# Mixed modes in the order channel, part, ky, and x1 as the stationary operand of its column transform

## The chip, the cores and the metric

The kernel runs on one core of one Trainium2 chip. The metric is device time in microseconds, the median of several executions. One execution was also profiled; every row below is from that one.

## The reference

```python
x = x + depthwise_conv(group_norm(x), gauss 9x9, edge padding)      # x: 16 x 32 x 128 x 128, fp32
ft = rfft2(group_norm(x), norm="ortho")[:, :, :32, :32]             # 32 x 32 modes
modes = einsum("bixy,ioxy->boxy", ft, w_real + 1j * w_imag)
x = x + irfft2(modes padded with zeros, s=(128, 128), norm="ortho")
```

Both normalizations are over one channel of one image (32 groups of 32 channels).

## The kernel before

The program is written out engine by engine, with semaphores between them. It has four stages.

**Setup** (to about 30 us) builds the banded matrices of the Gaussian, which is separable.

**The image loop** runs over 16 images in 8 steps of 4 channels, 128 steps. In step s, TensorE does in this order: the first band product of step s (L539, four fp32 matmuls 128x128x128), the second band product of step s-1 (L553), the column transform of step s-3 (L575) and the turn of step s-4 (L582). ScalarE normalizes what L539 wrote (L724, four per step); VectorE adds L553's result to x (L955), which gives x1, takes statistics of x1 (L960) and of the x of the next image (L879). SP stores x1 and loads x for two images ahead (L408, L412). Some steps carry more: the means and variances of x (L497, L502) and of x1 (L597 in step 1 of the next image, L544 in step 3), and the mode products L513 of the image before, in steps 4 and 6. L544 waits for VectorE's squares (L894). In images 6 to 13 the mixing weights are converted to pairs of float16 (ScalarE L752, VectorE L1002). GpSimd splits each image's modes into two float16 parts; for the last image VectorE does it.

The column transform takes two channels at a time as the moving operand against the 64-column table fh. Its output has the mode on the partitions and the image column along the free dimension. ScalarE copies it to SBUF (L745, `turnable`), TensorE transposes it (L582), and ScalarE copies the result to `amode` (L741), whence L513 takes it as its stationary operand.

**The mixing stage** (about 487 to 571 us) has 8 groups g of 4 blocks k, 32 periods. TensorE mixes the channels (L628, 48 small matmuls), ScalarE writes the result's float16 high part to `o16` (L778), VectorE the low part (L1021, which waits for L778). When a group's four blocks are in `o16`, its turning product (L642) runs, two of its eight parts in each period of the next group; the last group's eight run after the last mix. ScalarE and VectorE place the results in `omode` (L783, L1028) in turn. VectorE's own list in a period is: fill the block-diagonal operand of the next mix (three L1014, two L1016), L1021, L1028.

**The output stage** does the inverse transforms (L666, L677) and adds to the output in DRAM by accumulating stores from GpSimd (L472).

`o16` and `xdiag` lie in the same memory as the image loop's buffers.

Of the kernel before, what the change touches and what calls it, by code (L numbers as in the profile page):

```python
# [25 lines left out]
P = 128  # L26
# [3 lines left out]
Q = 4  # L30
# [69 lines left out]
def build(nc, x, filt, w_re, w_im, tab32, tab16, tabb, out):  # L100

    with ExitStack() as ctx:
# [103 lines left out]
        take = carve()  # L206
        xdiag = take([2, 2, KYC, 3, KQ, B], F16)

        o16 = take([2, 2, MODES, C], F16)
        omode = take([C, G, 2 * KQ, B], F16)  # L210
        ocols = omode.rearrange("p o g q b -> p b (o g q)")

# [2 lines left out]
        stat_1 = sb("stat_1", [P, 2, C // 2, 6])  # L215
        dev = sb("dev", [P, 2, C])
        squared = sb("squared", [P, P])
        turnable = sb("turnable", [P, 2, W])
        mean_x = sb("mean_x", [P, 2, C])
        rstd_x = sb("rstd_x", [P, 2, C])  # L220
        bias_x = sb("bias_x", [P, 2, C])
# [46 lines left out]
        s_ym = sem("x1_norm_product")  # L268
        s_yq = sem("x1_std")
        s_f1 = sem("row_modes")  # L270
        s_fe = sem("row_modes_out")
        s_ft = sem("row_modes_turned")
        s_a = sem("row_modes_placed")
        s_f2 = sem("modes_product")
        s_m = sem("modes_out")
# [206 lines left out]
        def _(pe):  # L482
# [47 lines left out]
            def step(p, e, j, fast):  # L530
                b, s = 2 * p + e, NQ * (2 * p + e) + j
                if fast and exists(s, NSTEP):
                    if isinstance(s, int) and s == 0:
                        pe.wait_ge(s_ba, 2 * NB)
                    pe.wait_ge(s_x[NOCT * e + j // 2], 16 * (p + 1))
                    wait(pe, s_v, s - 1)
                    for q in range(Q):
                        c = Q * j + q
                        mm = pe.matmul(ps_1[j % 2][:, q * P:(q + 1) * P], xs[:, e, c, :], tband[:, 0, c, :],  # L539
                                       start=True, stop=True)  # L540
                    mm.then_inc(s_1, 1)
                if exists(b - 1, B) and j == 3:
                    pe.wait_ge(s_ys, YS * (b - 1) + 4)
                    pe.matmul(ps_f2[:, 192:192 + P], avg[:, :], squared[:, :], start=True, stop=True).then_inc(s_ym, 1)  # L544
                if exists(b + 1, B) and j == 6:
                    x_var(b + 1)
                if exists(s - 1, NSTEP):
                    k, jk = (j - 1) % 2, (j - 1) % NQ
                    wait(pe, s_x1, s - 2)
                    if fast:  # L550
                        pe.wait_ge(s_v, s)
                        for q in range(Q):
                            mm = pe.matmul(ps_2[k][:, q * W:(q + 1) * W], v[:, k, q, :],  # L553
                                           tband[:, 1, Q * jk + q, :], start=True, stop=True)
                    else:
                        pe.wait_ge(s_blk, 2 + s)
                        for i in range(NB):
                            nj = min(JB, P - i * JB)
                            wait(pe, s_v, NB * (s - 1) + i - 1)
                            pe.matmul(ps_1[i % 2][:, 0:nj * Q * KS], place_g[:, i, :],  # L560
                                      blk_g[:, 0:nj, :].rearrange("p j n -> p (j n)"),
                                      start=True, stop=True).then_inc(s_1, 1)
                        pe.wait_ge(s_v, NB * s)
                        pe.wait_ge(s_z, 6 * s)
                        for q in range(Q):
                            for d in range(KS):
                                mm = pe.matmul(ps_2[k][:, q * W:(q + 1) * W], tgen[:, q * KS + d, :],
                                               zpad[:, k, q, d:d + W], start=d == 0, stop=d == KS - 1)
                    mm.then_inc(s_2, 1)
                if exists(s - FL, NSTEP):  # L570
                    k = (j - FL) % 2
                    pe.wait_ge(s_x1, s - FL + 1)
                    wait(pe, s_a, s - FL - 1)
                    for a in range(2):
                        mm = pe.matmul(ps_f1[k][a * 2 * MODES:(a + 1) * 2 * MODES, 0:2 * W], fh,  # L575
                                       x1[:, (j - FL) % 4, 2 * a:2 * a + 2, :].rearrange("p q w -> p (q w)"), start=True, stop=True)
                    mm.then_inc(s_f1, 1)
                if exists(s - FL - 1, NSTEP):
                    k = (j - FL - 1) % 2
                    pe.wait_ge(s_fe, s - FL)  # L580
                    for i in range(2):
                        mm = pe.transpose(ps_f1[k][:, (2 + i) * P:(3 + i) * P], turnable[:, i, :], ident32)  # L582
                    mm.then_inc(s_ft, 1)
                pb, nb = b - 1, b + 1
                if isinstance(b, int) and b == WMAX:
                    if j == 0:
                        pe.wait_ge(s_wm, 1)
                        pe.wait_ge(s_xq, WMAX + 1)
                        pe.transpose(ps_st[0:1, 320:320 + P], wpart[:, B:B + 1], ident32).then_inc(s_wt, 1)
                    if j == 2:  # L590
                        pe.wait_ge(s_wm, 3)
                        pe.matmul(ps_st[:, 448:449], avg[0:1, :], wrow[0:1, 1:2], start=True, stop=True).then_inc(s_wt, 1)
                if exists(pb, B):
                    if j == 1:
                        pe.wait_ge(s_bn1, C // 2 * b)
                        wait(pe, s_m, 2 * b - 2)
                        pe.matmul(ps_f2[:, 0:C], avg[:, :],  # L597
                                  stat_1[:, 1 - e, :, :].rearrange("p c (two k) -> p k c two", two=2)[:, 1],
                                  start=True, stop=True).then_inc(s_ym, 1)
                    if j == 4:  # L600
                        pe.wait_ge(s_ys, YS * pb + 7)
                        f2(pb, 1 - e, 0)
                    if j == 6:
                        f2(pb, 1 - e, 1)
                if exists(nb, B):
                    if j == 4:
                        if isinstance(b, int) and b == WMAX:
                            pe.wait_ge(s_wm, 4)
                        x_mean(nb)
# [23 lines left out]
            def turn(g, i):  # L633

                if i == 0:
                    pe.wait_ge(s_ol, NK * g + NK)
                n = 8 * g + i
                wait(pe, s_oa if i % 2 == 0 else s_ov, (n - 4) // 2 + 1)
                for a in range(4):
                    lhs = o16[:, g % 2, :, :, 4 * i + a].rearrange("p t y -> p (t y)")  # L640
                    for r, how in enumerate((asis, turned)):
                        mm = pe.matmul(ps_tr[i % 4][r * 2 * MODES:(r + 1) * 2 * MODES, a * P:(a + 1) * P], lhs, how,  # L642
                                       start=True, stop=True)
                mm.then_inc(s_ot, 1)
# [52 lines left out]
        def _(act):  # L697
# [16 lines left out]
            def step(p, e, j, fast):  # L714
# [19 lines left out]
                if exists(s - FL - 1, NSTEP):  # L734
                    ej = e if j > FL else 1 - e
                    jj = (j - FL - 1) % NQ
                    act.wait_ge(s_ft, s - FL)
                    if jj == 0:
                        wait(act, s_f2, 2 * (b - 1))
                    src = ps_f1[(j - FL - 1) % 2][:, 2 * P:4 * P].rearrange("p (i a k) -> p k a i", i=2, a=2)  # L740
                    act.copy(amode[:, ej, :, Q * jj:Q * jj + Q].rearrange("p k (a i) -> p k a i", a=2), src).then_inc(s_a, 1)  # L741
                if exists(s - FL, NSTEP):
                    act.wait_ge(s_f1, s - FL + 1)
                    wait(act, s_ft, s - FL)
                    act.copy(turnable[:, :, :].rearrange("p i w -> p (i w)"), ps_f1[(j - FL) % 2][:, 0:2 * W]).then_inc(s_fe, 1)  # L745
                if exists(nb, B) and j == 6:
                    x_std(nb)
                if j % 2 == 0 and (not isinstance(b, int) or CONV <= b < CONV + NCH):
# [25 lines left out]
            def copy_high(g, k):  # L774
                m = NK * g + k
                act.wait_ge(s_mx, m + 1)
                wait(act, s_ot, 8 * (g - 1))
                act.copy(o16[:, g % 2, 0, k * KYC:(k + 1) * KYC, :].rearrange("p y o -> p (y o)"),  # L778
                         ps_mix[k][:, 0:KYC * C]).then_inc(s_oh, 1)

            def place(g, i):
                act.wait_ge(s_ot, 8 * g + i + 1)
# [50 lines left out]
        def _(dve):  # L833
# [184 lines left out]
            def low(g, k):  # L1018
                m = NK * g + k
                dve.wait_ge(s_oh, m + 1)  # L1020
                dve.tensor_tensor(o16[:, g % 2, 1, k * KYC:(k + 1) * KYC, :].rearrange("p y o -> p (y o)"),  # L1021
                                  ps_mix[k][:, 0:KYC * C],
                                  o16[:, g % 2, 0, k * KYC:(k + 1) * KYC, :].rearrange("p y o -> p (y o)"),
                                  ALU.subtract).then_inc(s_ol, 1)

            def place(g, i):
# [65 lines left out]
```

## Time and profile before

| what | value |
|---|---|
| median of 3 executions | 744.58 us (743.49 to 746.51) |
| profiled execution | 748.43 us, span 746.8 us |
| mean granted TensorE clock | 0.968 of 2.4 GHz |
| PE busy, share of the span | 665.7 us, 89% |
| PE weight loads | 562.8 us, 75% |
| DVE | 546.1 us, 73% |
| ACT | 466.3 us, 62% |
| POOL | 246.6 us, 33% |

The span reaches from the first to the last instruction of the profiled execution. PE is TensorE's matmuls, PEld its weight loads, which overlap them; DVE is VectorE, ACT ScalarE, POOL GpSimd. Busy shares are averages over stages with different limits. An fp32 matmul appears as two records, and so does its weight load. Ends of matmuls are modelled; the distance between the starts of weight loads is the surer measure.

### The profile page before, as it was taken

To read this page: it belongs to the slowest core of one execution; us is meant where nothing else is said; L and a number is where in the kernel's file an instruction comes from. 1 tells how busy PE (TensorE), PEld (TensorE's weight loads), DVE (VectorE), ACT (ScalarE), POOL (GpSimd) and SP (SyncE) were. 2 spreads that over 40 slices of the span, in tenths; PEclk is the share of its full clock that TensorE was granted. 3 is DMA by queue.
4 is the path that set the end of the run, shared out by engine and by line. 5 is a ranking of instruction groups with operands and counts; after the bars stand their busy time and mean duration, and the time that the engine had idled before them with its cause. 6 is when DMAs were issued, how large, how long until landed. Compare 5 with 4: busy or idle time off the path is not lost. (4 is left out here: it accounts for less than half of the span.)

```text
span 746.8 us, 21827 instructions
## 1 busy us (share of the span) xinstructions
PE 665.7 (89%) x7603; PEld 562.8 (75%) x7603; DVE 546.1 (73%) x1354; ACT 466.3 (62%) x1110; POOL 246.6 (33%) x440
## 2 busy tenths in 40 slices
PE   6988899999999999999999999759999999888850
PEld 3677788778887787787887888559998888677740
DVE  5666788788788888888888855489996666555540
ACT  4864646656777878877877767346665665444430
POOL 0000321321322422421431431555551555444540
PEclk9998999999999999999999999969999999999995
DMA  9499698755555555465465423100000999999999
GB/s 248 105 249 250 172 226 188 220 156 149 150 155 146 152 160 150 140 167 147 135 169 154 138 82 85 39 4 4 4 4 2 189 206 206 206 206 206 206 206 168
DMA packets 161096, 111.11 MB, mean 149 GB/s; under 512 B 5001, under 2 KB 144393, under 8 KB 161033
## 3 DMA queue, kind: packets, MB, share of 16 engines
q1 hardware_dynamic: 143625, 76.70, 38.9%
q0 software_dynamic: 17408, 33.56, 24.8%
q8 instruction: 40, 0.66, 0.4%
q14 instruction: 23, 0.19, 0.1%
HBM read 43.13 MB, written 67.11 MB: 148 GB/s over the span
## 5 line engine op out<-in xcount | busy, mean ns | idle before, releaser
L724 ACT ACTIVATE arena<-bank,bias_x,rstd_x 128x128 f32<-128x128 f32 x512 | 192.5, 458 | 64.8 <-PE bank L539 61.5
L539 PE MATMUL bank<-arena 128*128 128x128 f32 x1024 | 139.6, 280 | 0.9 <-ACT arena L709 0.9
L553 PE MATMUL bank<-arena 128*128 128x128 f32 x1024 | 137.0, 277 | 1.9 <-DVE arena L955 1.0
L553 PEld LDWEIGHTS bank<-arena 128*128 128x128 f32 x1024 | 126.1, 194 | 2.6 <-DVE arena L955 1.5
L539 PEld LDWEIGHTS bank<-arena 128*128 128x128 f32 x1024 | 126.1, 194 | 1.4 <-ACT arena L709 1.0
L955 DVE TENSOR_TENSOR arena<-arena,bank 128x512 f32<-128x512 f32 x128 | 87.0, 680 | 42.7 <-PE bank L553 41.9
L879 DVE BATCH_NORM_STATS2 stat_x<-arena 128x6 f32<-128x256 f32 x256 | 95.6, 417 | 30.8 <-DMA arena<-in_x_dram 30.7
L677 PE MATMUL bank<-wall,t 128*64 128x256 f16 x1536 | 96.1, 275 | 15.7 <-DVE wall L1053 15.7
L472 POOL DMA_DIRECT2D out_dram<-wall x64 | 77.1, 1205 | 87.5 <-DVE wall L1059 81.6
L360 POOL TENSOR_TENSOR mstage<-mstage,dc 32x1 f32<-32x1 f32 x15 | 2.7, 179 | 300.9 <-ACT mstage L765 300.9
L960 DVE BATCH_NORM_STATS2 stat<-arena 128x6 f32<-128x256 f32 x256 | 98.0, 424 | 4.4
L677 PEld LDWEIGHTS bank<-wall,t 128*64 128x64 f16 x1536 | 78.9, 110 | 22.7 <-DVE wall L1053 16.0
L741 ACT COPY arena<-bank 128x256 f32<-128x256 f32 x128 | 47.8, 374 | 64.0 <-PE bank L582 64.0
L575 PE MATMUL bank<-arena,t 128*64 128x256 f32 x512 | 84.3, 408 | 1.0 <-ACT arena L741 1.0
L817 ACT ACTIVATE wall<-bank,wout 128x512 f32<-128x512 f32 x64 | 44.0, 688 | 59.7 <-DMA out_dram<-wall 55.4
L1059 DVE TENSOR_SCALAR wall<-bank,wout 128x512 f32<-128x512 f32 x64 | 48.0, 751 | 29.9 <-DMA out_dram<-wall 27.0
L1053 DVE SCALAR_TENSOR_TENSOR wall<-bank,wall 128x512 f16<-128x512 f32 x64 | 44.1, 691 | 31.9 <-ACT wall L812 31.9
L513 PE MATMUL bank<-t,arena 128*128 128x128 f32 x512 | 64.1, 280 | 1.0 <-ACT arena L741 0.6
L582 PEld LDWEIGHTS bank<-t,turnable 128*128 128x128 f32 x256 | 25.8, 141 | 50.1 <-issue 48.8
L513 PEld LDWEIGHTS bank<-t,arena 128*128 128x128 f32 x512 | 61.1, 196 | 1.5 <-issue 0.8
L582 PE MATMUL bank<-t,turnable 128*128 128x128 f32 x256 | 56.5, 303 | 0.4 <-ACT turnable L745 0.4
L456 POOL TENSOR_TENSOR arena<-modes,minus 32x256 f16<-32x256 f16 x64 | 41.4, 648 | 41.4 <-PE bank L628 31.9
(106 smaller groups left out, 882.6 us busy)
## 6 DMA issues: line engine op xcount, KB each, us to landing
arena<-in_x_dram SPq DMA_DIRECT2D x64, 512.0 KB, 4.4
out_dram<-arena SPq DMA_DIRECT2D x128, 256.0 KB, 2.5
out_dram<-wall POOLq DMA_DIRECT2D x64, 512.0 KB, 18.8
wall<-in_w_real_dram SPq DMA_DIRECT2D x16, 256.0 KB, 6.2
wall<-in_w_imag_dram SPq DMA_DIRECT2D x16, 256.0 KB, 6.7
arena<-in_tables_band_dram SPq DMA_DIRECT2D x1, 711.0 KB, 4.3
t<-in_tables_dram SPq DMA_DIRECT2D x1, 256.0 KB, 6.1
t<-in_tables_dram SPq DMA_DIRECT2D x1, 176.0 KB, 2.3
```

What stands on the lines that cost most here:

```text
L472: pool.dma_start(out_oct(t), obs[:, k, :, :], accum_op=ALU.add).then_inc(s_os[k], 16)
L513: mm = pe.matmul(ps_f2[:, i * P:(i + 1) * P], lhs, fw[r], start=r == 0, stop=r == 1)
L539: mm = pe.matmul(ps_1[j % 2][:, q * P:(q + 1) * P], xs[:, e, c, :], tband[:, 0, c, :], start=True, stop=True)
L553: mm = pe.matmul(ps_2[k][:, q * W:(q + 1) * W], v[:, k, q, :], tband[:, 1, Q * jk + q, :], start=True, stop=True)
L575: mm = pe.matmul(ps_f1[k][a * 2 * MODES:(a + 1) * 2 * MODES, 0:2 * W], fh, x1[:, (j - FL) % 4, 2 * a:2 * a + 2, :].rearrange("p q w -> p ( ...
L582: mm = pe.transpose(ps_f1[k][:, (2 + i) * P:(3 + i) * P], turnable[:, i, :], ident32)
L677: mm = pe.matmul(ps_c2[i][k % 2][half * 2 * MODES:(half + 1) * 2 * MODES, r * 2 * W:(r + 1) * 2 * W], hinv[a][:, 2 * i + r, :], src[:, hal ...
L724: ac = act.activation(v[:, j % 2, q, :], ps_1[j % 2][:, q * P:(q + 1) * P], ACT.Identity, bias=bias_x[:, e, c:c + 1], scale=rstd_x[:, e, c ...
L879: dve.bn_stats(stat_x[:, c // 2, :], xs[:, e, c:c + 2, :].rearrange("p c w -> p w c")).then_inc(s_bnx, 1)
L955: dve.tensor_tensor(x1[:, slot, :, :].rearrange("p q w -> p (q w)"), xs[:, ej, Q * jj:Q * jj + Q, :].rearrange("p q w -> p (q w)"), ps_2[k ...
L960: dve.bn_stats(stat_1[:, ej, (Q * jj + q) // 2, :], x1[:, slot, q:q + 2, :].rearrange("p q w -> p w q")).then_inc(s_bn1, 1)
L1059: dve.tensor_scalar(ob[:, k, 2:4, :, :], ps_c2[1][k % 2][:, :].rearrange("p (r u w) -> p r u w", r=2, u=2), wout[:, 0:1], None, ALU.mult). ...
```

## The change

Two edits. In the image loop, the column transform takes each channel's x1 (128 rows by 128 columns) as the stationary operand and fh (64 columns) as the moving one, four matmuls a step. The output then has the image column on the partitions already; the copy to `turnable` and the two transposes go, and ScalarE copies the result straight to `amode`, one step later.

In the mixing stage, `o16` is kept in the order channel, part, ky in place of part, ky, channel. The turning product's stationary operand (part and ky, 64 elements) is then contiguous, where its elements lay 32 apart. L778 and L1021 read PSUM and write `o16` with the channel as the outer and ky as the inner index.

```diff
-        o16 = take([2, 2, MODES, C], F16)
+        o16 = take([2, C, 2, MODES], F16)
...
-        turnable = sb("turnable", [P, 2, W])
...
                     pe.wait_ge(s_x1, s - FL + 1)
                     wait(pe, s_a, s - FL - 1)
-                    for a in range(2):
-                        mm = pe.matmul(ps_f1[k][a * 2 * MODES:(a + 1) * 2 * MODES, 0:2 * W], fh,
-                                       x1[:, (j - FL) % 4, 2 * a:2 * a + 2, :].rearrange("p q w -> p (q w)"), start=True, stop=True)
+                    for q in range(Q):
+                        mm = pe.matmul(ps_f1[k][:, q * 2 * MODES:(q + 1) * 2 * MODES], x1[:, (j - FL) % 4, q, :], fh,
+                                       start=True, stop=True)
                     mm.then_inc(s_f1, 1)
-                if exists(s - FL - 1, NSTEP):
-                    k = (j - FL - 1) % 2
-                    pe.wait_ge(s_fe, s - FL)
-                    for i in range(2):
-                        mm = pe.transpose(ps_f1[k][:, (2 + i) * P:(3 + i) * P], turnable[:, i, :], ident32)
-                    mm.then_inc(s_ft, 1)
...
-                    lhs = o16[:, g % 2, :, :, 4 * i + a].rearrange("p t y -> p (t y)")
+                    lhs = o16[:, g % 2, 4 * i + a, :, :].rearrange("p t y -> p (t y)")
...
-                    act.wait_ge(s_ft, s - FL)
+                    act.wait_ge(s_f1, s - FL)
                     if jj == 0:
                         wait(act, s_f2, 2 * (b - 1))
-                    src = ps_f1[(j - FL - 1) % 2][:, 2 * P:4 * P].rearrange("p (i a k) -> p k a i", i=2, a=2)
-                    act.copy(amode[:, ej, :, Q * jj:Q * jj + Q].rearrange("p k (a i) -> p k a i", a=2), src).then_inc(s_a, 1)
-                if exists(s - FL, NSTEP):
-                    act.wait_ge(s_f1, s - FL + 1)
-                    wait(act, s_ft, s - FL)
-                    act.copy(turnable[:, :, :].rearrange("p i w -> p (i w)"), ps_f1[(j - FL) % 2][:, 0:2 * W]).then_inc(s_fe, 1)
+                    src = ps_f1[(j - FL - 1) % 2][:, 0:Q * 2 * MODES].rearrange("p (q k) -> p k q", q=Q)
+                    act.copy(amode[:, ej, :, Q * jj:Q * jj + Q], src).then_inc(s_a, 1)
...
-                act.copy(o16[:, g % 2, 0, k * KYC:(k + 1) * KYC, :].rearrange("p y o -> p (y o)"),
-                         ps_mix[k][:, 0:KYC * C]).then_inc(s_oh, 1)
+                act.copy(o16[:, g % 2, :, 0, k * KYC:(k + 1) * KYC],
+                         ps_mix[k][:, 0:KYC * C].rearrange("p (y o) -> p o y", y=KYC)).then_inc(s_oh, 1)
...
-                dve.tensor_tensor(o16[:, g % 2, 1, k * KYC:(k + 1) * KYC, :].rearrange("p y o -> p (y o)"),
-                                  ps_mix[k][:, 0:KYC * C],
-                                  o16[:, g % 2, 0, k * KYC:(k + 1) * KYC, :].rearrange("p y o -> p (y o)"),
+                dve.tensor_tensor(o16[:, g % 2, :, 1, k * KYC:(k + 1) * KYC],
+                                  ps_mix[k][:, 0:KYC * C].rearrange("p (y o) -> p o y", y=KYC),
+                                  o16[:, g % 2, :, 0, k * KYC:(k + 1) * KYC],
                                   ALU.subtract).then_inc(s_ol, 1)
```

## Rows read from the trace of the kernel before

**Rows 1.** Windows: stretch, length, busy us PE PEld DVE ACT POOL, PEclk, DMA share, GB/s
```profile
240.00:320.00 80.00, 76.75 (x624) 64.55 (x624) 67.79 (x177) 63.96 (x162) 26.38 (x60) 1.00 0.53 148
640.00:700.00 60.00, 50.66 (x758) 42.99 (x760) 33.99 (x48) 27.61 (x48) 28.70 (x24) 1.00 1.13 206
```

**Rows 2.** Waits of TensorE, 0 to 160 and 160 to 460 us: total us, times, longest
```profile
PE bank L544 <- DVE squared L894: 6.5, 4, 2.7
...
PE bank L544 <- DVE squared L894: 8.4, 8, 1.4
```

**Rows 3.** Timeline of weight loads, one step: start us, us, line, shape, count [idle before]
```profile
306.39 0.97 PEld L539 LDWEIGHTS bank<-arena 128*128 128x128 f32 x8
307.28 0.97 PEld L553 LDWEIGHTS bank<-arena 128*128 128x128 f32 x8
308.37 0.20 PEld L575 LDWEIGHTS bank<-arena,t 128*64 128x64 f32 x4
308.95 0.20 PEld L582 LDWEIGHTS bank<-t,turnable 128*128 128x128 f32 x2 [0.39 <-issue]
309.12 0.97 PEld L539 LDWEIGHTS bank<-arena 128*128 128x128 f32 x8
```

**Rows 4.** Timeline of the mixing stage, one period
```profile
520.76 0.42 DVE L1021 TENSOR_TENSOR arena<-bank,arena 128x256 f16<-128x256 f32 x1
...
523.21 0.42 DVE L1021 TENSOR_TENSOR arena<-bank,arena 128x256 f16<-128x256 f32 x1
523.23 1.27 PEld L628 LDWEIGHTS bank<-wall,arena 128*128 128x128 f16 x48 [0.17 <-DVE arena L1014]
```

**Rows 5.** Timeline of weight loads around a product with 32 moving columns
```profile
311.86 0.30 PEld L597 LDWEIGHTS bank<-stat,avg 128*128 128x128 f32 x2
312.08 0.97 PEld L539 LDWEIGHTS bank<-arena 128*128 128x128 f32 x8
```

**Rows 6.** Timeline of VectorE and TensorE ahead of a late L544
```profile
305.74 0.69 DVE L955 TENSOR_TENSOR arena<-arena,bank 128x512 f32<-128x512 f32 x1 [0.89 <-PE bank L553]
...
314.71 0.43 DVE L879 BATCH_NORM_STATS2 stat_x<-arena 128x6 f32<-128x256 f32 x1 [1.35 <-DMA arena<-in_x_dram]
...
317.05 0.30 PEld L544 LDWEIGHTS bank<-squared,avg 128*128 128x128 f32 x2 [1.26 <-DVE squared L894]
```

**Rows 7.** Timeline of the end of the image loop
```profile
471.78 0.76 DVE L960 BATCH_NORM_STATS2 stat<-arena 128x6 f32<-128x256 f32 x2
...
473.27 0.30 PEld L597 LDWEIGHTS bank<-stat,avg 128*128 128x128 f32 x2
...
475.75 0.19 DVE L983 TENSOR_REDUCE own<-pick 128x1 f32<-128x32 f32 x1
...
476.33 0.37 ACT L741 COPY arena<-bank 128x256 f32<-128x256 f32 x1 [0.53 <-PE bank L582]
...
476.82 3.29 PEld L513 LDWEIGHTS bank<-t,arena 128*128 128x128 f32 x16 [0.76 <-issue]
...
480.86 1.86 PEld L513 LDWEIGHTS bank<-t,arena 128*128 128x128 f32 x16 [0.76 <-ACT mstage L765]
```

**Rows 8.** Timeline of weight loads after the last mix
```profile
566.14 4.67 PEld L642 LDWEIGHTS bank<-t,arena 128*64 128x64 f16 x80
```

**Rows 9.** Groups by line: busy us, mean ns of one | idle before, releaser
```profile
L745 ACT COPY turnable<-bank 128x256 f32<-128x256 f32 x128 | 48.7, 381 | 0.1
L741 ACT COPY arena<-bank 128x256 f32<-128x256 f32 x128 | 47.8, 374 | 64.0 <-PE bank L582 64.0
L1053 DVE SCALAR_TENSOR_TENSOR wall<-bank,wall 128x512 f16<-128x512 f32 x64 | 44.1, 691 | 31.9 <-ACT wall L812 31.9
L752 ACT ACTIVATE wall<-wall,wscale x32 | 38.8, 1212 | 0.1
L812 ACT ACTIVATE wall<-bank 128x512 f16<-128x512 f32 x64 | 37.8, 592 | 16.8 <-PE bank L666 16.8
L1002 DVE SCALAR_TENSOR_TENSOR wall<-wall,wscale x32 | 35.3, 1102 | 0.0
```

More of the change, by code:

```diff
@@ L270, in build @@
         s_f1 = sem("row_modes")
-        s_fe = sem("row_modes_out")
-        s_ft = sem("row_modes_turned")
         s_a = sem("row_modes_placed")
```

## The prediction

> **What bounds the kernel now.** I read the table of windows first, since the program has four stages with different limits. In the image loop (about 30 to 476 us) TensorE is busy 76.75 of 80 us at the full granted clock and VectorE 67.79; in the output stage the DMA engines are the full ones [rows 1]. That last stage is fed by accumulating stores, holds none of the edited lines, and simply starts earlier or later. I then asked what TensorE waits for. Between 160 and 460 us, 88 steps, it waits for one thing: the variance product L544 on VectorE's L894, 8.4 us in 8 of 11 images; there were 4 such waits in the images before that [rows 2]. So the loop is a TensorE issue stream with one stall in 12 of the 16 images, and an edit there is priced in TensorE issue time. ScalarE's waits for the transposes L582 are idle time of an engine off the path; removing them is worth nothing by itself.
>
> The stream of one step, as weight loads in order of time: L539 at 306.39, L553 at 307.28, L575 at 308.37, L582 at 308.95, the next L539 at 309.12 [rows 3]. A full-width fp32 group of four matmuls (8 load and matmul records) takes 0.89 us, 0.111 a record. L553 is the same shape but is followed after 1.09: the 64-column loads of L575 come 0.20 late. L575 takes 0.58, of which 0.39 is the "issue" gap before the transposes, and the transposes 0.17. A step is 2.73 us.
>
> In the mixing stage the period is that between two L1021, 2.45 us [rows 4]. There VectorE runs without a gap that matters, and TensorE waits 0.17 us a period for VectorE's copies (L1014). VectorE is the bound, by little.
>
> **The change, part by part.**
>
> *Column transform (TensorE).* Removed per step: the two L575, the two L582 and the late start ahead of L575: 0.20 + 0.58 + 0.17 = 0.95 us [rows 3]. Added: four matmuls with x1 as a 128x128 stationary operand and 64 moving columns, so 8 load and matmul records. No row has this shape. Nearest from above is L539, 0.111 a record with 128 moving columns. From below there is L597, with 32 moving columns: its two records hold the engine from 311.86 to 312.08, 0.11 a record [rows 5]. A fourfold shorter moving operand gains nothing, so the load sets the pace, and 64 columns lie between: 8 x 0.111 = 0.89. Both ends agree. The bound on the bad side is that the 0.20 belongs to L553 and stays: then 1.09. I take 0.89, as L539 in front of L553 shows no such gap. Gain 0.06 us a step, 128 x 0.06 = 7.7 us before stalls.
>
> A page of the Trainium skill speaks against this: "TensorE: Matmul & The Clock Gate", Part 3, says that a weight load overlaps matmuls in flight only where the row groups differ; all loads here use all rows. By it the loads would no longer hide. The trace disagrees: L539's 8 loads and 8 matmuls take 0.89 us together, while one full-width load alone costs 0.11. It stays a rival, priced below from rows.
>
> *The stall takes part of it back.* L544 is late because VectorE is: from 305.74, its last wait for TensorE (the product of step 6), it works through to a wait of 1.35 us for the x transfer at 314.71, then a weight conversion and the squares; L544 starts at 317.05 [rows 6]. Neither VectorE's work nor the transfer shrinks. Between that product and L544 lie four of the image's eight column transforms, so in a stalled image half the gain becomes a longer wait: 12 x 4 x 0.06 = 2.9. Net 7.7 - 2.9 = 4.8 us; were all 16 images stalled, 3.8; were none, 7.7.
>
> *ScalarE in the loop.* L745 goes; L741 now reads what L575's successor wrote, in the same element order with 64-element steps. It stays at 374 ns. It no longer waits within a step, and the waits on s_f1, s_a and the x1 slots keep their counts. TensorE does not wait for ScalarE [rows 2], so this is worth 0 in the loop. Should ScalarE turn out to be needed, it has 0.4 us more room a step.
>
> *End of the loop.* Here the old chain is visible [rows 7]. VectorE's last statistics start at 471.78 and take 0.76 for two, so end at 472.54, but L597 starts at 473.27, behind column transforms that wait for ScalarE's copies. Without them I put L597 at 472.6. L983 ends 475.94, 2.67 after L597, hence at 475.3. The mode product L513 waits also for the last amode copy, 476.33 plus 0.37, and starts at 476.82; with no second hop through ScalarE that copy ends by about 474.5 (an estimate: one 0.89 transform and one 0.37 copy behind L597, with their waits). So L513 starts at 475.4: 1.45 us earlier. Its 16 loads take 3.29 us where the next L513 takes 1.86: TensorE ran at half its clock there (1.2 GHz) after some 3.5 us from L597 on with holes between its products. By the estimates above the new stream is dense to about 473.8 and then open for 1.6 us, so I expect the full clock, another 1.4. Tail: -2.9; without the clock -1.45. What is next behind it, the split of the last image on VectorE, follows the product and shifts with it.
>
> *Turning product.* The stationary operand becomes contiguous. In the steady mixing stage TensorE has slack, so nothing. It counts only after the last mix: 80 loads in 4.67 us, 58 ns each [rows 8]. Least gain 0, as 64 columns may cost that anyway; most about 1.3 us, when the evacuations L1028 and L783 pace the drain. I take 0.2, near the low end, since only this short drain sees it.
>
> *L778 and L1021.* Both now read PSUM with the elements of a run 32 words apart, and write float16 in runs of 8. L1021 is on VectorE, the bound: 32 of them, nothing hides it. No row has VectorE reading PSUM with steps. Against a cost: on ScalarE, L741 reads PSUM one element at a time with steps, and takes 374 ns, like the contiguous L745 at 381 [rows 9]. For a cost: from SBUF, with steps, VectorE's L1002 takes 1102 ns for 512 elements where L1053 takes 691, 0.80 ns an element; ScalarE's L752 against L812 likewise [rows 9]. So the memory decides: nothing if PSUM behaves on VectorE as on ScalarE, up to 256 x 0.80 = 0.205 us each, 32 x 0.205 = 6.6 us, if it behaves like SBUF. I take 0, because ScalarE pays for steps in SBUF and not in PSUM. L778 reads PSUM as L741 does; it may cost up to 0.2 more by L752, which is covered in a steady period: a mix starts 2.45 us ahead of the next, at 520.8, its loads take 1.27 and L778 about 0.4, so L778 is done by some 522.6, and L1021 starts at 523.21 [rows 4]. Without that cover (my estimate: the first group's four blocks and the last block, which have little beside them) it is at most 5 x 0.2 = 1 us.
>
> The Trainium skill has a rule here too, in "Vector Engine (DVE) Microarchitecture Reference", 5.2 (the SBUF access granule): a port loses about 0.65 cycle an element unless elements come in pairs of adjacent words. My estimate from it, 256 x 0.68 ns x 32, is 5.6 us. L1002 agrees with it for SBUF; no run shows it for VectorE on PSUM.
>
> **Sum.** On the profiled execution of 748.43 us (span 746.8): -4.8 - 2.9 - 0.2 + 0 = -7.9, so 740.5. That execution lies 3.85 us above the median of 744.58; the same shift gives 736.7.
>
> **The rivals.**
> - *A: VectorE pays for steps in PSUM.* The mixing period goes from 2.45 to 2.65, +6.6: net -1.3, 743.3. For it L1002; against it L741.
> - *B (slower): the late 0.20 does not go.* If it is caused by L553's own end, the column transform costs 1.09 for 0.95: +0.14 x 128 = 18, less the tail's 3: about 760. It decides from 0.119 us a record on, where 8 records reach 0.95. Against it: L539 to L553 is 0.89, and L597's records are 0.11.
> - *C: no overlap of load and matmul* (the page's rule above). A record is then 0.11 for the load plus about 0.056 for 64 moving columns (half of the 0.111 that bounds 128): 8 x 0.166 = 1.33, +0.38 x 128 = 49: about 790. L539 speaks against it.
> - *D: the stall takes nearly all.* VectorE has 12 us free in 80; if its queue is late in every image by the time of L544, the loop gives about 1 us; with the tail and the clock 4: 740.6 to 741.5.
> - *E: more than forecast.* No image absorbs (7.7), tail 2.9, turning drain 1.3: -11.9, 732.7.
>
> **Numbers.** Differences under 0.5% (3.7 us) can hardly be told from no change. Forecast, 733.5 to 740: 0.58. A 0.18; D 0.06; E 0.07; B 0.08; C 0.03. Faster: forecast and E, 0.65. Same: A and D, 0.24. Slower: B and C, 0.11. The range 732 to 745 holds forecast, A, D and most of E; it leaves out B, C and the far ends, some 0.15.
>
> **What would show it.** Right: the weight loads of a step pass from L553 to the column transform after 0.89 and on to L539 after another 0.89, a step of 2.67; L544's waits grow by about 0.24 us in stalled images; L513 of the last image starts within 3 us of L597 at full clock; L1021 stays at 424 ns and the mixing period at 2.45; TensorE's wait for L1014 grows as L642 shrinks. Wrong: column-transform records slower than 0.119 us; L1021 at 0.6 us; a wait of TensorE on ScalarE's copy; a new wait ahead of L553.

## The result, and the profile after

The changed kernel takes 740.8 us (740.28 to 741.32, 4 runs) against 745.27 us for the kernel before beside it: ratio 0.9942, 95% interval 0.9917 to 0.9966. A second comparison gave 741.32 against 745.1, ratio 0.9928 (0.9901 to 0.9956). By the ratios the change is worth 4.3 and 5.4 us. The forecast had the sign, and its range holds the result, but its size was 7.9 us. The profiled execution after has a span of 738.6 us, 8.2 under the one before. That looks like the forecast come true and is not: those two executions lie 3 us above and half a microsecond below their medians. More profiled executions, below, show where the difference between the two goes.

Line numbers have moved: L539, L553 and L575 are now L536, L550 and L572, L544 is L541, L597 is L588, L513 is L510, L955 is L942, L1014, L1021 and L1028 are L1001, L1008 and L1015, L628 and L642 are L619 and L633, L741 and L778 are L732 and L765.

The window of the image loop, the first line of [rows 1], reads after the change:

```profile
240.00:320.00 80.00, 76.36 (x679) 75.79 (x679) 69.72 (x175) 57.65 (x144) 26.05 (x60) 1.00 0.56 154
```

TensorE is still the full engine, now with weight loads that are as busy as its matmuls (75.79 us, before 64.55). One step of its weight loads, the timeline that answers to [rows 3]:

```profile
191.10 0.97 PEld L536 LDWEIGHTS bank<-arena 128*128 128x128 f32 x8
...
191.99 0.97 PEld L550 LDWEIGHTS bank<-arena 128*128 128x128 f32 x8
...
192.89 0.97 PEld L572 LDWEIGHTS bank<-t,arena 128*128 128x128 f32 x8
...
193.78 0.97 PEld L536 LDWEIGHTS bank<-arena 128*128 128x128 f32 x8
```

L550 hands over after 0.90, the new column transform after 0.89, and the step is 2.68 us where it was 2.73. What TensorE waits for, 0 to 160 and 160 to 460 us (total, times, longest), answers to [rows 2]:

```profile
PE bank L588 <- DVE stat L947: 5.2, 4, 1.6
PE bank L541 <- DVE squared L881: 3.5, 3, 1.3
...
PE bank L541 <- DVE squared L881: 11.1, 9, 1.8
```

The wait of the variance product has grown from 8.4 to 11.1 us in the same 300 us, and the mean product L588 waits more in the first images (5.2 us, before 2.1), where the variance product itself waits less (3.5 us, before 6.5). A period of the mixing stage, which answers to [rows 4]:

```profile
518.65 0.42 DVE L1008 TENSOR_TENSOR arena<-bank,arena 128x256 f16<-128x256 f32 x1
...
519.98 0.48 PEld L633 LDWEIGHTS bank<-t,arena 128*64 128x64 f16 x16
...
521.10 0.42 DVE L1008 TENSOR_TENSOR arena<-bank,arena 128x256 f16<-128x256 f32 x1
521.13 1.34 PEld L619 LDWEIGHTS bank<-wall,arena 128*128 128x128 f16 x48 [0.68 <-DVE arena L1001]
```

The 16 turning loads take 0.48 us, 30 ns each. The period is 2.45 as before; all that the turning product gave up stands in TensorE's wait for the fill copies, 0.68 where it was 0.17. The groups by line that answer to [rows 9]:

```profile
L732 ACT COPY arena<-bank 128x256 f32<-128x256 f32 x128 | 49.3, 385 | 2.7 <-PE bank L572 2.7
...
L1008 DVE TENSOR_TENSOR arena<-bank,arena 128x256 f16<-128x256 f32 x32 | 13.6, 425 | 2.8 <-ACT arena L765 2.0
L765 ACT CAST arena<-bank 128x256 f16<-128x256 f32 x32 | 11.9, 372 | 30.7 <-PE bank L619 30.7
```

VectorE's low part reads PSUM with steps at 425 ns, ScalarE's high part at 372. Before the change, without steps, they took 424 and 372: reading PSUM with steps of 32 words cost nothing on either.

### The profile page after: what moved, and what is told of

It is laid out like the page before. It is cut to its first block and busy times, and to the rows that moved or that the text cites. A ratio compares the mean times of both kernels' runs of the same rounds, so it can differ in the third digit from the quotient of the medians.

```text
span 738.6 us, 22076 instructions
## 1 busy us (share of the span) xinstructions
PE 644.8 (87%) x7859; PEld 606.0 (82%) x7859; DVE 544.0 (74%) x1354; ACT 419.1 (57%) x982; POOL 245.1 (33%) x440
## 5 line engine op out<-in xcount | busy, mean ns | idle before, releaser
L536 PE MATMUL bank<-arena 128*128 128x128 f32 x1024 | 143.2, 283 | 0.9 <-ACT arena L700 0.9
L550 PE MATMUL bank<-arena 128*128 128x128 f32 x1024 | 136.9, 277 | 2.2 <-DVE arena L942 1.4
L572 PE MATMUL bank<-t,arena 128*128 128x64 f32 x1024 | 129.3, 270 | 0.0
L550 PEld LDWEIGHTS bank<-arena 128*128 128x128 f32 x1024 | 125.9, 194 | 2.8 <-DVE arena L942 1.8
L536 PEld LDWEIGHTS bank<-arena 128*128 128x128 f32 x1024 | 125.7, 194 | 1.0 <-ACT arena L700 1.0
L572 PEld LDWEIGHTS bank<-t,arena 128*128 128x128 f32 x1024 | 125.5, 193 | 0.0
L942 DVE TENSOR_TENSOR arena<-arena,bank 128x512 f32<-128x512 f32 x128 | 87.3, 682 | 42.1 <-PE bank L550 41.1
L510 PE MATMUL bank<-t,arena 128*128 128x128 f32 x512 | 65.8, 283 | 0.7 <-ACT mstage L752 0.5
L619 PE MATMUL bank<-wall,arena 128*128 128x32 f16 x1536 | 44.6, 180 | 21.4 <-DVE arena L1001 21.2
L619 PEld LDWEIGHTS bank<-wall,arena 128*128 128x128 f16 x1536 | 41.4, 98 | 26.5 <-DVE arena L1001 19.6
L510 PEld LDWEIGHTS bank<-t,arena 128*128 128x128 f32 x512 | 61.3, 196 | 1.1 <-ACT mstage L752 0.7
```

Source lines behind the costliest of these rows:

```text
L510: mm = pe.matmul(ps_f2[:, i * P:(i + 1) * P], lhs, fw[r], start=r == 0, stop=r == 1)
L572: mm = pe.matmul(ps_f1[k][:, q * 2 * MODES:(q + 1) * 2 * MODES], x1[:, (j - FL) % 4, q, :], fh, start=True, stop=True)
L619: mm = pe.matmul(ps_mix[k][:, y * C:(y + 1) * C], lhs, wpairs[:, :, wp, t, g * MODES + k * KYC + y, :], start=i == 0, stop=i == len(terms) ...
L942: dve.tensor_tensor(x1[:, slot, :, :].rearrange("p q w -> p (q w)"), xs[:, ej, Q * jj:Q * jj + Q, :].rearrange("p q w -> p (q w)"), ps_2[k ...
```

## The experiments

Each kernel ran beside the kernel before on the same chip in five rounds. Gains in us are one minus the ratio, times the median of the kernel before.

**The two parts alone.** `f1_only` is the changed kernel with the four edits that concern `o16` taken back; `o16_only` is the kernel before with those four.

```diff
f1_only, against the changed kernel
-        o16 = take([2, C, 2, MODES], F16)
+        o16 = take([2, 2, MODES, C], F16)
...
o16_only, against the kernel before
-        o16 = take([2, 2, MODES, C], F16)
+        o16 = take([2, C, 2, MODES], F16)
...
```

> The column transform alone; the mixed modes stay in the old order. Theory 1 (the loop's gain is half absorbed by the wait of the variance product, the tail gives 1.7 us): 3 to 6 us faster than the kernel before, mixing stage with a period of 2.45 us and a drain of 58 ns a load as before. Rival (the wait takes all of the loop's gain): only the tail, 1.7 us faster, within 0.3%.

Measured: 742.43 us against 745.1, ratio 0.9959 (0.9939 to 0.9979), 3.1 us. This is the low end of the first theory and inside what the rival allows: the tail gives its 1.7 us up to the mode product, of which 1.3 are left at the first mix, and less than 2 comes from a loop of 128 shorter steps.

> The order of the mixed modes alone; column transform and transposes stay. Theory 1 (only the ends of the mixing stage see the shorter turning product): 1.4 to 2.1 us faster, 16 turning loads in about 0.48 us for 0.97, period still 2.45 us, VectorE's low part at 424 ns, TensorE's wait for the fill copies about 0.5 us longer in each period. Rival (the steady periods shrink too, as TensorE and VectorE were almost equal): period 2.3 us or less, 5 us faster or more.

Measured: 742.54 us, ratio 0.9968 (0.9949 to 0.9987), 2.4 us. Timeline of the weight loads at the end of its mixing stage:

```profile
557.45 0.47 PEld L642 LDWEIGHTS bank<-t,arena 128*64 128x64 f16 x16
558.59 1.27 PEld L628 LDWEIGHTS bank<-wall,arena 128*128 128x128 f16 x48 [0.67 <-DVE arena L1014]
559.89 0.48 PEld L642 LDWEIGHTS bank<-t,arena 128*64 128x64 f16 x16
...
563.02 0.92 PEld L642 LDWEIGHTS bank<-t,arena 128*64 128x64 f16 x32 [0.51 <-DVE arena L1021]
564.12 1.18 PEld L642 LDWEIGHTS bank<-t,arena 128*64 128x64 f16 x32 [0.17 <-ACT arena L783]
```

The steady period stays at 2.44; the gain is at the ends, as the first theory has it. The whole mixing stage takes 80.8 us where it took 82.4, and 1.4 of the 1.6 us lie behind the start of the last mix. The turning loads after the last mix now wait for the copies of ScalarE and VectorE that empty their banks.

**Both kernels again.** No edit.

> The changed kernel again. Theory 1: the sum of the two parts, 4 to 8 us faster than the kernel before; if the profiled execution of before was a slow one of its kind, near 4.5, ratio 0.994; if the first comparison's executions were the odd ones, near 8, ratio 0.989.

> The kernel before against itself, ratio 1.000 within 0.3%. Its profile tells whether the half clock between 61 and 67 us, seen in the first profile, comes back: if it is usual, the second image takes 33 us again; if it was that execution's own, some 29 to 31 us and a span 2 to 3 us shorter than 746.8.

Measured: 741.32 us, ratio 0.9928, for the changed kernel, nearer the first case; the two parts alone had 3.1 and 2.4 us, together 5.5. The kernel before against itself gave 743.97, ratio 0.9981 (0.9962 to 1.0001). Its second image took 31.7 us, between the two cases, and its span was 745.2, 1.6 shorter than 746.8. Between 61 and 67 us the granted clock is 0.72, where the first profile has 0.50 and `o16_only` 1.00. Its profile has no half clock at the end of the loop. First the kernel before in its second profiled execution, then the changed kernel in its second (timelines of weight loads from the last mean product on):

```profile
470.79 0.30 PEld L597 LDWEIGHTS bank<-stat,avg 128*128 128x128 f32 x2
...
474.33 1.86 PEld L513 LDWEIGHTS bank<-t,arena 128*128 128x128 f32 x16 [0.76 <-issue]
476.85 1.86 PEld L513 LDWEIGHTS bank<-t,arena 128*128 128x128 f32 x16 [0.65 <-ACT mstage L765]
```

```profile
469.94 0.30 PEld L588 LDWEIGHTS bank<-stat,avg 128*128 128x128 f32 x2
...
472.40 3.46 PEld L510 LDWEIGHTS bank<-t,arena 128*128 128x128 f32 x16 [0.47 <-DVE pick L968]
476.54 1.86 PEld L510 LDWEIGHTS bank<-t,arena 128*128 128x128 f32 x16 [0.68 <-ACT mstage L752]
```

From the mean product to the mode product it is 3.54 us before and 2.46 after: that part of the tail holds. But the first mode product ran at half its clock in 1 of the 5 profiled executions with the old column transform (the one that the forecast was made from) and in 2 of the 6 with the new one.

**The wait of the variance product taken away**, in either kernel, by one list. Step 1 of the loop then takes statistics of x up to channel 23 only, so it no longer needs the last quarter of x (channels 24 to 31). What moves is one VectorE instruction for two channels, 24 and 25, and not four statistics, as the expectations below say; it goes to step 2, behind the squares.

```diff
-            EARLY, LATE = (0, 4, 10, 16), (16, 22, 26, 28, C)
+            EARLY, LATE = (0, 4, 10, 16), (16, 22, 24, 28, C)
```

> The kernel before, with four of VectorE's statistics of the next image's x moved from step 1 to step 2 of the loop, behind the squares, so that step 1 no longer waits for the last quarter of x. Theory 1 (the wait of the variance product L544 comes from that transfer): the waits of 1.1 to 1.5 us in about 13 images go, 10 to 16 us faster than the kernel before. Rival (VectorE's own backlog makes L544 late): the wait only moves, under 3 us.

Measured: 735.16 us against 745.81, ratio 0.9851 (0.9832 to 0.9871), 11.1 us. No wait of L544 is left, and none of VectorE's waits for the x transfer (13.0 us from 160 to 460 us in the kernel before). The moved instruction takes 0.43 us, less than the waits of 1.1 to 1.5 that went: they came from the transfer.

> The changed kernel with the same move. Theory 1 (the wait swallows half of the loop's gain): without the wait the shorter step counts in full, 0.45 us an image, so this is 9 to 11 us faster than the same move on the kernel before, against 4.5 to 5.4 without the move. Rival (the wait swallows nothing, the step is simply worth less than 0.06 us): the distance stays at about 5.

Measured: 724.94 us, ratio 0.9728 (0.9710 to 0.9746), 20.3 us under the kernel before. That is 9.2 us under `before_late` by the ratios and 10.2 by the medians. The distance between the two kernels has about doubled, as the first theory says. The distance between mean products of x is one image; first `before_late`, then `after_late` (timelines of weight loads):

```profile
288.79 0.30 PEld L497 LDWEIGHTS bank<-stat_x,avg 128*128 128x128 f32 x2
...
315.16 0.30 PEld L497 LDWEIGHTS bank<-stat_x,avg 128*128 128x128 f32 x2
```

```profile
282.90 0.30 PEld L494 LDWEIGHTS bank<-stat_x,avg 128*128 128x128 f32 x2
...
308.81 0.30 PEld L494 LDWEIGHTS bank<-stat_x,avg 128*128 128x128 f32 x2
```

26.37 and 25.91 us: 0.46 an image, 0.058 a step. All images from 6 on agree with these within 0.01.

**VectorE relieved in the mixing stage.** ScalarE does the third of the four fill copies, in either kernel (the counts of its semaphores follow).

```diff
-                pe.wait_ge(s_xv, 5 * m + 5)
+                pe.wait_ge(s_xv, 4 * m + 4)
...
-                pe.wait_ge(s_xa, m + 1)
+                pe.wait_ge(s_xa, 2 * m + 2)
...
-                q = KQ - 1
+                for q in (2, 3):
...
+                    act.copy(dst, src).then_inc(s_xa, 1)
...
-                for q in range(KQ - 1):
+                for q in range(2):
```

> The kernel before, with one of VectorE's three fill copies of a mixing period (the third quarter of the partitions) done by ScalarE. Theory 1 (VectorE sets the period of 2.45 us, TensorE's mix and turn of 1.30 and 0.97 us come right behind): TensorE becomes the bound, period 2.3 us, 3 to 5 us faster. Rival (TensorE already sets the period): unchanged.

Measured: 743.04 us against 745.81, ratio 0.9963 (0.9946 to 0.9979), 2.8 us, just under the 3 to 5 expected. The period is 2.34, with TensorE's records back to back:

```profile
516.19 1.27 PEld L628 LDWEIGHTS bank<-wall,arena 128*128 128x128 f16 x48
...
517.49 0.97 PEld L642 LDWEIGHTS bank<-t,arena 128*64 128x64 f16 x16
...
518.53 1.27 PEld L628 LDWEIGHTS bank<-wall,arena 128*128 128x128 f16 x48
```

> The changed kernel with the same fill copy on ScalarE. Theory 1 (the halved turning product is hidden behind VectorE in 28 periods): the period falls below what the kernel before can reach, to 2.2 us, set by ScalarE's 2.18 us of work; 6 to 8 us faster than the changed kernel, 10 to 13 under the kernel before. Rival (the period is set by the chain from mix to fill, not by VectorE's load): still 2.4 us.

Measured: 732.11 us, ratio 0.9826 (0.9805 to 0.9846), 13.0 us under the kernel before and 10.2 under `before_q2`. The mixing stage, from its first mix to the first product of the output stage, is 71.9 us, in `before_q2` 78.2, in the kernel before 82.4, in the changed kernel 80.2. So the shorter turning product is worth 6 us there once VectorE is out of the way. Periods now alternate between about 2.05 and 2.25, mean 2.15, a little shorter than the 2.18 that I had expected from ScalarE's work.

**Both moves on the changed kernel.** The two edits above together.

> The changed kernel with both moves: four statistics of x behind the squares, and one fill copy on ScalarE. Theory 1 (the two waits lie in different stages and add up): 8 to 9 us under the changed kernel with the first move alone, about 716 us, 29 us under the kernel before. Rival (what the loop saves is lost to the mixing stage): 721 us or more.

Measured: 716.33 us against 745.59, ratio 0.9598 (0.9568 to 0.9628), 30 us, and 8.6 under `after_late` by the medians. The two add up. This is the fastest version.

## Why the prediction was right in sign and too large

The profiled executions of kernels with either column transform, each with its full image loop as it is (without the moved statistics), in us; images are counted from 0, by the distance between mean products of x:

| | old transform: before, before_again, o16_only, before_q2 | new: after, after_again, f1_only, after_q2 |
|---|---|---|
| first five intervals together (step 4 of image 0 to step 4 of image 5) | 147.9, 145.5, 145.4, 145.3 | 143.3, 146.4, 145.7, 143.9 |
| next interval (to step 4 of image 6) | 27.1, 27.2, 27.6, 27.5 | 29.6, 28.1, 29.6, 29.7 |
| mean of the seven after that | 27.76, 27.64, 27.62, 27.75 | 27.46, 27.42, 27.36, 27.47 |

- **The column transform's price** was right: 8 records in 0.89 us, a step shorter by 0.05 to 0.06. `after_late` shows it in full, 0.46 an image. Rivals B and C are out. The row of the old kernel that decided was L597, whose fourfold shorter moving operand cost the same.
- **The stall takes part of it back.** Mechanism right, and shown by removing it: the distance between the kernels goes from 4 or 5 us to 9 or 10. Its size is the step that failed, as "in a stalled image half the gain becomes a longer wait", net 4.8 us. In the seven later images it held: 0.27 kept of 0.46, forecast 0.24. In image 6, the first with weight conversions, the wait did more than grow by 0.24: from 0.65 to 1.12 us in the four executions with the old transform it went to 2.02 to 2.08 with the new one, and TensorE came out of it at half clock in three of four executions. There 1.9 us are lost (means 29.2 and 27.3), as much as the seven other images gain. The execution that kept the clock, `after_again`, loses 0.7 there, the other three 2.3. In the first five intervals, where the weights are loaded too, the means differ by 1.2 us and single executions by 2 to 3. From step 4 of image 0 to the last L553 (now L550), with the last two images, the loop kept 2.0 us, not 4.8 (means 430.2 and 428.2; single executions of one kind differ by up to 3). Rival D, the stall taking nearly all, with 740.6 to 741.5, has the measured time, but by luck: it has VectorE late in every image and 1.4 us from the clock, while seven images kept more than half of their gain, one lost as much as they gained, and the clock gave nothing.

Image 6 of the changed kernel, weight loads in the first fence and VectorE in the second:

```profile
202.36 0.30 PEld L541 LDWEIGHTS bank<-squared,avg 128*128 128x128 f32 x2 [2.02 <-DVE squared L881]
202.58 0.97 PEld L550 LDWEIGHTS bank<-arena 128*128 128x128 f32 x8
203.47 1.39 PEld L572 LDWEIGHTS bank<-t,arena 128*128 128x128 f32 x8
204.74 1.83 PEld L536 LDWEIGHTS bank<-arena 128*128 128x128 f32 x8
206.45 1.41 PEld L550 LDWEIGHTS bank<-arena 128*128 128x128 f32 x8
207.78 0.97 PEld L572 LDWEIGHTS bank<-t,arena 128*128 128x128 f32 x8
```

```profile
200.01 0.43 DVE L866 BATCH_NORM_STATS2 stat_x<-arena 128x6 f32<-128x256 f32 x1 [2.13 <-DMA arena<-in_x_dram]
200.42 1.09 DVE L989 SCALAR_TENSOR_TENSOR wall<-wall,wscale  x1
```

The same place in the kernel before had a wait of 0.65 and no loss of clock. The windows over it, first after, then before (length, busy times, clock in the third column from the end):

```profile
202.00:207.00 5.00, 4.64 (x28) 4.64 (x29) 4.76 (x16) 0.49 (x3) 0.00 (x0) 0.69 0.50 132
```

```profile
205.00:210.00 5.00, 4.54 (x39) 3.73 (x37) 4.69 (x17) 4.18 (x11) 0.00 (x0) 1.00 0.29 79
```

VectorE waits for the transfer 2.13 us here against 0.84. The transfer itself is longer: it lands 5.4 to 5.5 us after its issue in the four executions with the new transform, 4.2 to 4.7 in the four with the old one. DMA over it, first after (194.55 to 200), then before (199.31 to 203.5): queue, packets, MB, share of 16 engines; the transfer's size and time to landing.

```profile
q8 instruction: 1, 0.02, 1.3%
...
arena<-in_x_dram SPq DMA_DIRECT2D x1, 512.0 KB, 5.4
```

```profile
q14 instruction: 1, 0.01, 0.7%
...
arena<-in_x_dram SPq DMA_DIRECT2D x1, 512.0 KB, 4.2
```

A load of instructions on queue q8 falls into this transfer in each of the four new executions and in none of the old ones. Its packet takes some 1.1 us of one DMA engine (1.3% of 16 engines over 5.45 us, an estimate), and for the last 1.1 us of the transfer the queues move less than 25 GB/s. That points to the load of code as the cause, but no run moved it, and one image later in the kernel before such a load falls into the end of a transfer that lands after 4.4 us. So it is argued, not shown. Without the wait for the transfer the interval is 25.9 like its neighbours. Nor is it shown that the clock fell for the longer wait: in `after_again` it waited as long, 2.06 us, and kept the clock.

- **The end of the loop** was forecast to give 1.45 by the copies. From the last L553 to the mode product 6.96 us became 5.20, which is 1.76. The other 1.4, the clock, was a mistake of another kind: the half clock came in one of the old executions only, the one that I had, and I booked its removal as a gain of the change. Nor does the open time ahead of the product decide it, as the forecast had it: in `after_again` (half clock) and `f1_only` (full clock) the rows from the last L550 to L510 agree within 0.01 us. The rows after that answer to [rows 7]:

```profile
466.92 0.77 DVE L947 BATCH_NORM_STATS2 stat<-arena 128x6 f32<-128x256 f32 x2
...
467.74 0.30 PEld L588 LDWEIGHTS bank<-stat,avg 128*128 128x128 f32 x2
...
469.11 0.37 ACT L732 COPY arena<-bank 128x256 f32<-128x256 f32 x1 [0.80 <-PE bank L572]
...
470.18 0.19 DVE L970 TENSOR_REDUCE own<-pick 128x1 f32<-128x32 f32 x1
470.20 3.46 PEld L510 LDWEIGHTS bank<-t,arena 128*128 128x128 f32 x16 [0.48 <-DVE pick L968]
```

The amode copy is there at 469.5, and VectorE's sums are what L510 waits for now. What is next behind it was forecast to shift with it, and does so only in part. VectorE's first instruction on the last mode products, in `before_again` and in `f1_only`, both at full clock:

```profile
477.37 0.15 DVE L360 TENSOR_TENSOR mstage<-mstage,dc 32x1 f32<-32x1 f32 x1 [2.71 <-ACT mstage L765]
```

```profile
475.85 0.15 DVE L357 TENSOR_TENSOR mstage<-mstage,dc 32x1 f32<-32x1 f32 x1 [2.73 <-issue]
```

In the new kernel ScalarE's copy is done earlier, but VectorE still starts 2.73 us after its instruction before, and the profile shows nothing that it waits for. From the last band product to the first mix it is 18.5 us in `before_again`, `o16_only` and `before_late` and 17.2 or 17.3 in `f1_only` and `after_late`: 1.2 to 1.3 us are left of the 1.76.

- **The turning product** was mis-sized: 0.2 booked, 1.4 measured. From the start of the last mix to the output stage it was 6.95 us and is 5.58. I had taken the low end because only the drain sees it; the bound of 1.3 was the value. The rows that answer to [rows 8]:

```profile
559.68 3.31 DVE L1015 CAST arena<-bank 128x512 f16<-128x512 f32 x5
559.82 0.92 PEld L633 LDWEIGHTS bank<-t,arena 128*64 128x64 f16 x32 [0.52 <-DVE arena L1008]
...
560.91 1.18 PEld L633 LDWEIGHTS bank<-t,arena 128*64 128x64 f16 x32 [0.17 <-ACT arena L770]
```

Five L1015 in 3.31 us pace the drain. The whole stage went from 82.4 to 80.2. Of the other 0.7 us, some 0.5 is one long period near the first turning parts, 2.8 to 2.9 us between two L1021 in the executions with the old order. It is missing in `after` and `after_again`, but stands at 3.06 in `o16_only` and `after_late`, which have the new order too. So the new order gives 1.5 to 1.6 for certain, and what removes the long period is not shown.

- **The steady mixing period** stayed at 2.45, as forecast, with VectorE the bound; `before_q2` and `after_q2` show it.
- **Rival A** is out: L1008 takes 425 ns for 424. The Trainium skill's rule in "Vector Engine (DVE) Microarchitecture Reference", 5.2, by which I estimated 5.6 us, agrees with [rows 9] for SBUF (0.80 ns more an element) and does not carry over to PSUM here.
- **The Trainium skill's rule** in "TensorE: Matmul & The Clock Gate", Part 3, that loads overlap matmuls in flight only across row groups, is contradicted by the new column transform too: 8 full-width loads and 8 matmuls in 0.89 us, 0.11 a load.

Summed without the clock: loop 2.0, tail up to the first mix 1.3, mixing stage 2.1, together 5.4, against 4.3 and 5.4 measured. The forecast was 2.8 too high in the loop and 1.4 in the clock, and 1.9 too low in the mixing stage: that it is off by only 2.5 to 3.6 us is in part luck, as these errors have opposite signs.

## What to carry to other kernels

Price an edit to a saturated engine's stream in that stream, then ask which wait inside the loop is fixed by something that the edit does not touch; here a transfer that was needed one step too early swallowed most of 128 shorter steps, together with a half clock behind the longest wait, and moving one instruction out of its way freed them. A shorter instruction on an engine that is second by a little shows nothing until the first is relieved, so try the relief before the edit is judged. A clock or a transfer that one profiled execution shows is not yet a property of the kernel: look at a second execution before it enters a sum.

## What the runs showed of the hardware that was not expected

A float16 stationary operand of 64 columns loads in 30 ns when it is contiguous (16 in 0.48 us) and in 58 to 61 when its elements lie 64 bytes apart (16 in 0.97, 80 in 4.67). A 128-column fp32 load costs 0.11 us whether 128, 64 or 32 columns follow it. And the weight loads of the old column transform, 64 columns with 256 moving columns behind them, came 0.20 us late behind those of L553 in each step; those of the new one do not. The runs do not tell which of the two numbers of columns did it.
